# Rotary partners by a second product on TensorE in half of the steps

**Trace summary.** The page is one execution under the profiler, slowest core; times in us unless marked ns, Lnnn a source line. Parts: engine busy times, 40 slices in busy tenths (PEclk is TensorE's granted clock), DMA queues, the critical chain, the costliest instruction groups (busy, mean ns, idle before and its releaser), DMA issues.

```text
span 151.4 us, 5751 instructions
## 1 busy us (share of the span) xinstructions
PE 139.2 (92%) x2148; PEld 101.9 (67%) x2148; DVE 121.0 (80%) x210; ACT 108.8 (72%) x327; POOL 106.9 (71%) x186
## 2 busy tenths in 40 slices
PE   6988689797988969999999999999999999999992
PEld 5765366544865846767686668676777885949991
DVE  6879989999999899999899678979999974443021
ACT  4893706797893999628989948985599768973530
POOL 8878979988849898768698789893688008613800
PEclk9999999999999999999999999999999999999999
DMA  5897122320014310015230100013011127020231
GB/s 129 260 280 194 40 52 64 93 51 0 26 48 108 80 46 4 0 39 143 49 77 13 56 9 4 28 48 78 17 26 30 35 52 210 6 69 4 69 104 37
DMA packets 17788, 10.14 MB, mean 67 GB/s; under 512 B 2528, under 2 KB 16864, under 8 KB 17760
## 3 DMA queue, kind: packets, MB, share of 16 engines
q1 hardware_dynamic: 16816, 9.18, 22.8%
q10 hardware_dynamic: 944, 0.59, 1.6%
HBM read 3.21 MB, written 2.10 MB: 35 GB/s over the span
## 4 chain that ended last, share of the span: by engine, by line
PE 68%; DVE 12%; issue 7%; POOL 5%; ACT 5%; DVEq 0%; POOLq 0%; ACTq 0%
PE bank_o L1171 19%; PE bank_s L1161 17%; PE bank_s L1123 9%; PE bank_qk L1100 7%; PE bank_qk L1141 6%; PE bank_t L1148 4%; DVE neg_max L418 4%; DVE eT L428 3%; POOL k_spread L676 2%; PE bank_t L1155 2%; PE bank_t L1092 2%; POOL xn L684 2%; PE bank_o L1110 2%; ACT xn L874 2%; DVE shifted L421 2%
## 5 line engine op out<-in xcount | busy, mean ns | idle before, releaser
L1171 PEld LDWEIGHTS bank_o<-w_sb,gelu 128*128 128x128 f32 x256 | 31.0, 191 | 3.8 <-issue 3.0
L1171 PE MATMUL bank_o<-w_sb,gelu 128*128 128x128 f32 x256 | 33.5, 279 | 0.0
L1161 PE MATMUL bank_s<-nT,w1s_sb 128*128 128x512 f32 (+1 forms) x80 | 31.7, 515 | 0.8 <-ACT nT L946 0.8
L952 ACT ACTIVATE gelu<-bank_s 128x512 f32<-128x512 f32 (+1 forms) x40 | 19.2, 511 | 8.9 <-PE bank_s L1161 7.1
L940 ACT ACTIVATE expd<-shifted 128x1024 f32<-128x1024 f32 x16 | 16.9, 1056 | 8.8 <-DVE shifted L421 8.6
L760 POOL TENSOR_TENSOR sin_qk<-swap_qk,rope_sb 128x512 f32<-128x512 f32 (+1 forms) x16 | 18.3, 1141 | 6.1 <-issue 5.1
L428 DVE STREAM_TRANSPOSE eT<-expd 128x1024 f32<-128x1024 f32 x16 | 19.5, 1226 | 2.3 <-ACT expd L940 2.3
L418 DVE TENSOR_REDUCE neg_max<-bank_s 128x32 f32<-128x1024 f32 x16 | 19.5, 1217 | 1.9 <-PE bank_s L1123 1.6
L421 DVE TENSOR_TENSOR shifted<-bank_s,neg_max 128x1024 f32<-128x1024 f32 x16 | 19.6, 1225 | 1.5
L1161 PEld LDWEIGHTS bank_s<-nT,w1s_sb 128*128 128x128 f32 x80 | 13.5, 190 | 7.5 <-issue 6.8
L1123 PE MATMUL bank_s<-k_spread,qT 64*32 64x256 f32 x512 | 16.9, 381 | 0.6 <-DMA k_spread<-kT 0.6
(11 more groups left out here) (88 smaller groups left out, 269.4 us busy)
## 6 DMA issues: line engine op xcount, KB each, us to landing
x_sb<-x_in SPq DMA_DIRECT2D x7, 256.0 KB, 4.9
v_diag<-v_pad SPq DMA_DIRECT2D x24, 72.0 KB, 2.2
block_out<-x_sb SPq DMA_DIRECT2D x6, 256.0 KB
k_spread<-kT SPq DMA_DIRECT2D x40, 32.0 KB, 1.9
v_diag<-v_pad SPq DMA_DIRECT2D x16, 36.0 KB, 2.6
w_sb<-w_in SPq DMA_DIRECT2D x2, 256.0 KB, 3.9
block_out<-x_sb SPq DMA_DIRECT2D x4, 128.0 KB
k_spread<-kT SPq DMA_DIRECT2D x24, 16.0 KB, 1.8
```

The lines of the kernel that those rows point to most:

```text
L952: nc.scalar.activation(gelu[m % 2][:, c, cols(lo, hi)], bank_s[:, c, cols(lo, hi)], ACT.Gelu_apprx_tanh).then_inc(b_g, hi - lo)
L1161: nc.tensor.matmul(bank_s[:, c, cols(lo, hi)], w1s_sb[:, P * c:P * (c + 1)], nT[:, cols(lo, hi)], start=True, stop=True).then_inc(b_h, hi ...
L1171: last = nc.tensor.matmul(bank_o[:, DIM * t:DIM * (t + 1)], gelu[m % 2][:, c, P * t:P * (t + 1)], w2_sb[:, c, :], start=(c == 0 and t == l ...
```

**Starting point.**

- Median of three runs: 153.61 us (153.49 to 153.76)
- Profiled execution, its own time: 153.22 us
- Its span in the profile: 151.4 us
- TensorE matmul (PE) busy: 139.2 us, 92%
- TensorE weight load (PEld) busy: 101.9 us, 67%
- VectorE (DVE) busy: 121.0 us, 80%
- ScalarE (ACT) busy: 108.8 us, 72%
- GpSimd (POOL) busy: 106.9 us, 71%
- Granted TensorE clock: 1.0 throughout

**Reference program.**

```python
h = layer_norm(x) * (t_emb @ w_scale) + t_emb @ w_offset
q = rotary(split(h @ wq / sqrt(128)))      # 16 heads of 8
k = rotary(split(h @ wk))
v = split(h @ wv)
y = softmax(q @ k.T) @ v
x = x + merge(y) @ wo
out = x + gelu(layer_norm(x, mlp_ln_scale) @ w1) @ w2
# rotary: xs = stack([-x2, x1]) of neighbouring pairs; x * cos + xs * sin
```

**Modification.** In steps 0 to 3 the partners come from a second product of hT with weights whose columns are permuted by xor 8 (loaded as a further input), written to banks 2 and 3 of bank_s, and ScalarE copies them to swap_qk. Steps 4 to 7 still shuffle. Further, the instruction order of all engines is new: among other things VectorE takes the offset additions of steps 2, 4 and 6 and half of step 7, which were on GpSimd; it evicts v of step 0, rotates step 2's q and step 6's k, clears one half of k_spread and v_diag 1; ScalarE clears a half of k_spread; 15 of the 20 keep_busy products of 256 columns are gone.

```diff
+PROJECTED = (0, 1, 2, 3)
+        wqkx_sb = sb("wqkx_sb", [P, 2 * DIM])
...
+            sp.dma_start(wqkx_sb[:, :], wqkx).then_inc(s_wx_w, LANDED)
...
+        def wait_partners(engine, m, hi, j):
+            n = hi if m in SPLIT else ST if j == 0 else 2
+            if m in PROJECTED:
+                engine.wait_ge(s_px, projected(m, n))
+            else:
+                engine.wait_ge(s_swap, shuffled(m, n))
...
+            def take_partners(m, part):
+                act.wait_ge(s_qx, projected(m, 2 * part + 2))
+                for j, free in enumerate((s_qT, s_kT)):
+                    if m in SPLIT or part == 1 - j:
+                        after(act, free, done(m - 1))
+                if m in SPLIT:
+                    src = bank_s[:, 2 + part, :].rearrange("p (j c) -> p j c", j=2)
+                    to = swap_qk[:, :, cols(2 * part, 2 * part + 2)]
+                else:
+                    src, to = bank_s[:, 3 - part, :], swap_qk[:, 1 - part, :]
+                nc.scalar.activation(to, src, ACT.Copy).then_inc(s_px, 2)
...
+            def project_partners(m, lo=0, hi=ST):
+                pe.wait_ge(s_hT, done(m, hi))
+                if m == min(PROJECTED):
+                    pe.wait_ge(s_wx_w, LANDED)
+                n = P * (hi - lo)
+                for j in (1, 0):
+                    dst = bank_s[:, 2 + lo // 2, n * j:n * (j + 1)] if m in SPLIT else bank_s[:, 2 + j, :]
+                    last = nc.tensor.matmul(dst, wqkx_sb[:, P * j:P * (j + 1)], hT[m % 2][:, cols(lo, hi)],
+                                            start=True, stop=True)
+                    if m not in SPLIT:
+                        last.then_inc(s_qx, 2)
+                if m in SPLIT:
+                    last.then_inc(s_qx, 2)
...
             pe.wait_ge(s_warm, 1)
-            keep_busy(bank_s[:, 3, :], 5)
             modulation()
             transpose_norm(0, 0, 2)
-            keep_busy(bank_s[:, 3, :], 2)
-            pe.wait_ge(s_mod, 2)
-            pe.wait_ge(s_attn_w, 3 * LANDED)
-            project_qk(0, 0, 2)
+            keep_busy(bank_s[:, 3, :], 3)
+            project_partners(0, 0, 2)
...
             project_qk(1)
+            pe.wait_ge(s_px, projected(0, 4))
+            keep_busy(bank_s[:, 3, :], 1)
+            project_partners(1)
             logits(0, 0)
-            keep_busy(bank_s[:, 3, :], 1)
+            pe.wait_ge(s_px, projected(1, 4))
+            logits(0, 1)
...
-            swap_partners(1, 0)
             cosine_products(1, 0)
...
+            take_partners(1, 0)
+            take_partners(1, 1)
...
+        "wqkx_in": np.concatenate([wq[:, other], wk[:, other]], 1),
```

More of the change, by code:

```diff
@@ L306, in _ @@
                 load_x(m)
-            place_k(0, 0, 0, 2)
-            place_k(0, 0, 2, 4)
             place_v(0, 0, 2)
+            place_k(0, 1, 0, 2)
+            place_k(0, 1, 2, 4)
             place_v(0, 2, 4)
             place_k(1, 0)
+            place_k(1, 1)
             place_v(1)
-            place_k(2, 1)
+            place_v(2)
             place_k(2, 0)
-            place_v(2)
             place_v(3)
+            place_k(3, 1)
             place_k(3, 0)
-            place_k(3, 1)
+            store(0, 0, 2)
+            place_v(4)
             place_k(4, 1)
-            store(0, 0, 2)
-            store(0, 2, 4)
-            place_v(4)
+            place_k(4, 0)
             place_v(5)
@@ L332, in _ @@
             place_k(7, 0, 2, 4)
+            store(0, 2, 4)
+            store(1)
+            store(2)
             place_v(7, 0, 2)
+            store(3)
             place_v(7, 2, 4)
-            for m in range(1, 7):
+            for m in range(4, 7):
                 store(m)
@@ L483, in normalise_dve, with evict_v_dve @@
                 last.then_inc(s_xn, hi - lo)
[L485 to L489, removed]
+            def evict_v_dve(m, lo=0, hi=ST):
+                u = m % 2
+                dve.wait_ge(s_v, done(m, hi))
+                if m == 0:
+                    dve.wait_ge(s_vones, 1)
+                after(dve, s_vp, done(m, lo))
+                for i in parts_of(m - 2, lo, hi):
+                    after(dve, s_vd[u][i], landed(m - 2, i))
+                nc.vector.tensor_copy(
+                    v_pad[u][:, lo:hi, :, 0:HEAD_DIM].rearrange("p t h d -> p (t h) d"),
+                    bank_o[:, cols(lo, hi)].rearrange("p (n d) -> p n d", d=HEAD_DIM)).then_inc(s_vp, hi - lo)
             def add_offset_dve(m, lo=0, hi=ST):
@@ L550, in _ @@
             rotate_dve(0, 0, 0, 2)
+            cosine_products(1, 0)
             modulate(2)
-            swap_partners(1, 0)
-            cosine_products(1, 0)
+            evict_v_dve(0, 2, 4)
+            cosine_products(1, 1)
+            add_offset_dve(2)
             shift(0, 0)
-            swap_partners(1, 1)
-            cosine_products(1, 1)
+            shift(0, 1)
+            modulate(3)
             transpose_exp(0, 0)
-            shift(0, 1)
+            transpose_exp(0, 1)
             divide(0, 0)
-            modulate(3)
             transpose_y(0, 0, 2)
-            transpose_exp(0, 1)
+            divide(0, 1)
+            transpose_y(0, 2, 4)
             residual(0, 0, 2)
@@ L596, in _ @@
             shift(3, 0)
+            transpose_y(2)
             swap_partners(4, 0)
             cosine_products(4, 0)
+            swap_partners(4, 1)
+            residual(2)
             shift(3, 1)
+            transpose_exp(3, 0)
+            transpose_exp(3, 1)
             cosine_products(4, 1)
-            transpose_y(2)
             mlp_residual(0, 2, 4)
[L603 to L606, removed]
             modulate(6)
+            divide(3, 1)
             divide(3, 0)
-            divide(3, 1)
             transpose_y(3)
-            shift(4, 1)
+            add_offset_dve(6)
             cosine_products(5, 0)
@@ L614, in _ @@
             shift(4, 0)
+            shift(4, 1)
+            swap_partners(5, 1)
             cosine_products(5, 1)
             transpose_exp(4, 1)
-            normalise_dve(7, 0, 2)
-            swap_partners(5, 1)
             residual(3)
@@ L623, in _ @@
             divide(4, 0)
+            modulate(7, 2, 4)
             transpose_y(4)
-            modulate(7, 2, 4)
+            shift(5, 0)
+            residual(4)
+            add_offset_dve(7, 0, 2)
+            shift(5, 1)
             cosine_products(6, 0)
             swap_partners(6, 0)
-            residual(4)
-            shift(5, 0)
-            shift(5, 1)
+            transpose_exp(5, 1)
+            transpose_exp(5, 0)
             swap_partners(6, 1)
-            transpose_exp(5, 0)
             cosine_products(6, 1)
-            transpose_exp(5, 1)
+            rotate_dve(6, 1)
             divide(5, 0)
@@ L651, in _ @@
             transpose_y(6)
+            shift(7, 1)
+            residual(6)
+            transpose_exp(7, 1)
             transpose_exp(7, 0)
-            residual(6)
-            shift(7, 1)
+            divide(7, 1)
             divide(7, 0)
@@ L706, in x_inv_sigma_sums @@
                 n = ST * XA.index(m) + hi
-                pool.wait_ge(s_sums[m], 2 * hi)
+                for s in range(m, m + (hi + ST - 1) // ST):
+                    pool.wait_ge(s_sums[s], 2 * min(hi - ST * (s - m), ST))
                 nc.gpsimd.tensor_tensor(msq_x[:, k], negm_x[:, k], negm_x[:, k], ALU.mult).then_inc(s_moments, hi - lo)
@@ L930, in evict_v @@
                     act.wait_ge(s_vones, 1)
+                after(act, s_vp, done(m, lo))
                 for i in parts_of(m - 2, lo, hi):
@@ L1187, in _ @@
             pe.wait_ge(s_mod, 2)
+            pe.wait_ge(s_attn_w, 3 * LANDED)
+            pe.wait_ge(s_mod, 2)
             project_v(0, 0, 2)
-            keep_busy(bank_s[:, 3, :], 2)
+            project_qk(0, 0, 2)
             project_qk(0, 2, 4)
@@ L1192, in _ @@
             transpose_norm(1)
-            keep_busy(bank_s[:, 3, :], 1)
+            project_partners(0, 2, 4)
             pe.wait_ge(s_vp, done(0, 2))
             project_v(0, 2, 4)
-            keep_busy(bank_s[:, 3, :], 1)
             pe.wait_ge(s_hs, done(1))
             transpose_norm(2)
-            pe.wait_ge(s_swap, done(0))
             pe.wait_ge(s_cos, done(0))
             project_qk(1)
+            pe.wait_ge(s_px, projected(0, 4))
+            keep_busy(bank_s[:, 3, :], 1)
+            project_partners(1)
             logits(0, 0)
-            keep_busy(bank_s[:, 3, :], 1)
+            pe.wait_ge(s_px, projected(1, 4))
+            logits(0, 1)
             pe.wait_ge(s_vp, done(0))
             project_v(1)
-            keep_busy(bank_s[:, 3, :], 2)
-            logits(0, 1)
             pe.wait_ge(s_hs, done(2))
-            keep_busy(bank_t, 4)
-            pe.wait_ge(s_swap, done(1))
+            transpose_norm(3)
             pe.wait_ge(s_cos, done(1))
+            keep_busy(bank_qk, 1)
+            pe.wait_ge(s_shift[1], 1)
+            project_partners(2)
             weigh(0, 0)
```

(204 more changed lines are left out.)

208 lines of the change are left out of this document (104 added, 104 removed).

**Outcome.** Change in run time: +4.1%.

The changed kernel took 159.93 us (median of four runs, 159.02 to 160.72) beside 153.55 us for the kernel before: 1.0412 times as long, 95% interval 1.0355 to 1.0469. The forecast was 151.9 us. Ratios here leave out executions in a disturbed state of the chip, which the medians contain; the ratios decide.

The account below looks back on a forecast made before the run. The prediction took VectorE to bound the kernel up to about 60 us and TensorE after. Minus 2.1 us on VectorE plus 0.4 us on TensorE gave minus 1.7 us: 151.9 us, range 149.9 to 154.5.

Parts of the forecast that it names:

- VectorE bounds the kernel up to about 60 us: Between 10 and 60 us: shuffles of 5.9 us leave VectorE, 3.8 us come back, so 2.1 us are saved.
- Fillers and products nearly cancel on TensorE: Up to 60 us: second products add 6.9 us, fillers fall from 7.4 to 1 us; net +0.3 to +0.5 us.
- TensorE's 7.4 us of idle time leaves room: Between 10 and 60 us: TensorE can do the stretch in 48 us, at 43 us of work.
- ScalarE's copies fit: Between 10 and 60 us: eight copies at 587 ns, 4.7 us, fit into 13.6 us of ScalarE's idle time.
- The new order: Up to 60 us: offset additions, v evictions and q's rotation give VectorE five passes over 512 columns, 3.8 us.
- The way to the other side: Second product waits for bank_s, copies queue behind ScalarE's sums, freed 2.1 us become waits: 155.2 us; chance of slower 0.28.

**Why the prediction was wrong.**

**The main cause: TensorE got more work than before, its idle time took up none of it, and the time freed on VectorE was worth almost nothing. A placement of transfers in the new order added 1.5 of the 4.1 per cent.** Three runs in the old order show the first part. With the shuffles of steps 0 to 3 simply left out the kernel was 0.35% faster (0.995 to 0.998 of the time), half a microsecond. With the second products added and used by nobody, shuffles kept and five fillers out, it took 1.027 times as long (1.019 to 1.036). With products, copies and no shuffles it took 1.031 times as long (1.026 to 1.036): the q and k projection of step 4 started 3.49 us late, and from 10 us to it TensorE was busy 3.50 us longer, with 7.4 us of idle time as before. In the changed kernel that projection is 4.70 us late. With four of step 1's eight k transfers put back on ScalarE's queue it is 2.14 us late, and TensorE busy 2.0 us longer than before.

Step by step:

- *VectorE bounds the kernel up to about 60 us, as it is busy 47.4 of 50 us, so 2.1 us less work on it is 2.1 us less time.* This is the step that failed. A high busy share was read as a pace: 5.9 us of shuffles left out gave 0.5 us. In the changed kernel VectorE waited 2.9 us for logits and 2.8 us for transposes (0.9 and 0.1 us before), and the 2.1 us never came. The chain of waits of the kernel before passes through all engines in turn, and of its eight shuffles between 10 and 60 us it holds two (start us, us, what):

```profile
22.29 0.76 DVE swap_qk L401 x2
...
35.09 0.71 DVE swap_qk L401
```

- *Fillers and products nearly cancel on TensorE, +0.4 us.* This term was too small. It set products at their time back to back (6.9 us) against fillers by the sum of their records (7.4 to 1 us), which overlap in the pipe. A filler back to back takes 0.43 us in the chain of the kernel after; by that an estimate for the eleven that went is 4.7 us, and 2.2 us of extra work remain. With the k transfers on two queues TensorE was in fact busy 2.0 us longer from 10 us to the projection of step 4 (0.7 us of it a piece of the MLP done earlier), in the changed kernel itself 4.2 us longer, with the clock at 0.83 from 30 to 40 us. The five warm-up fillers gave nothing back, as the engine waits 5.5 us in their place and the first transposes start when they did.
- *TensorE's 7.4 us of idle time leaves room.* It did not: from 10 us to the projection of step 4 TensorE idled 7.4 us before, 7.4 us in the old order with products and 7.9 us in the changed kernel. Those gaps end with what other engines deliver, and taken together they did not get smaller.
- *ScalarE's copies fit.* This held as far as it was measured: 4.7 us at 588 ns, and products without copies cost nearly as much (1.027, 1.019 to 1.036) as products with them (1.031).
- *The new order* was priced only by what it moves to VectorE, not by its queues. One placement in it costs some 2.3 us: the eight k transfers of step 1 in one queue. With four of them on ScalarE's queue again the changed kernel took 1.026 times the time before (1.024 to 1.028) instead of 1.041, its logits of step 1 began 1.24 us earlier and took 2.26 us instead of 3.50, as the clock's dip went away. The Trainium skill, "DMA: Bandwidth & Descriptors", section "Issuing engines are not separate DMA queues", says that starting transfers from several engines saves only the issuing sequencer's time, usually a small part. The trace agrees with the first half, with about 0.6 us an issue; here, with eight in a row between k and its logits, it wasn't small.
- *The way to the other side*, waits at bank_s and copies behind sums with 155.2 us, had the direction. TensorE did wait 1.9 us before step 2's second product. But the size was too small (159.9 us measured), the copies weren't the main cost, and the k transfers weren't in it.

What stays open: how much of the changed kernel's 4.1% the products cost within the new order. The placement of k took 1.5%, and the 2.6% that remain are near the 3.1% of the old order with products, but no run parts them further. Taking the products out of the new order made it slower still (1.080), at a lower granted clock (0.58 from 30 to 40 us), so that run prices nothing. The warm-up fillers, put back alone, gave 1.035, which doesn't stand clear of 1.041. What the five fillers taken out of the old order cost or gave by themselves was not run.

**What to carry to other kernels.**

A busy share of 95% on an engine isn't the pace of a stretch; leave the work in question out for one run, and see what its time is worth before paying for it on another engine. Filler work that sits in a wait gives nothing back when it goes, so price it and the work that replaces it by the same measure, back to back. Compare stretches up to the same place in the work, not up to the same time. Where a chain crosses a queue of small transfers, count the issues in a row as time on the chain.

**What the runs showed of the hardware.**

Less work made the kernel slower: with the products left out of the new order TensorE waited up to 4.0 us at a time, the granted clock fell to 0.58 between 30 and 40 us, and the time rose from 159.93 to 166.53 us. This was traced in a run of 168.22 us; the other runs of that kernel had a mean clock of 0.94 to 0.95. The Trainium skill, "TensorE: Matmul & The Clock Gate", section "What's actually happening", says that the throttled state is the default and activity releases it. By that the waits let the clock fall; the trace agrees, with 0.58 after those waits and 1.00 throughout in the kernel with its 20 fillers. A single placement showed the like: in the changed kernel TensorE waited 1.87, 0.17, 0.62 and 1.36 us between 26 and 34.3 us, and the clock of 30 to 40 us is 0.83; with four of the k transfers on another queue the last of these waits was gone, the clock stayed at 1.00, and the kernel took some 2.3 us less. One of the changed kernel's four runs had a clock of 1.00 as well and took 159.02 us, so the dip is only a part of these 2.3 us.
